# MLA attention fed from latents kept in SBUF, with projections between its products and its reciprocals moved to GpSimd

### What is the reference?

```python
# layernorm(x) goes in; B, S, NH, D_LATENT = 8, 4096, 16, 256; RoPE width 32
c_q = x @ W_DQ
Qc = (c_q @ W_UQ).reshape(B, S, N_HEADS, 64).transpose(0, 2, 1, 3)
Qr = rope((c_q @ W_QR).reshape(B, S, N_HEADS, 32).transpose(0, 2, 1, 3))
c_kv = x @ W_DKV
Kc = (c_kv @ W_UK).reshape(B, S, N_HEADS, 64).transpose(0, 2, 1, 3)
Kr = broadcast(rope((x @ W_KR)[:, None]))          # one for all heads
V = (c_kv @ W_UV).reshape(B, S, N_HEADS, 64).transpose(0, 2, 1, 3)
scores = clip(einsum('bhqd,bhkd->bhqk', [Qc, Qr], [Kc, Kr]), -80, 80)
weights = softmax(where(causal, scores, -inf) / sqrt(96))
x = x + (weights @ V) @ W_O
x = x + ffn(layernorm(x)); x = x + window_attention(layernorm(x)); x = x + ffn(layernorm(x))
```

### Which lines change?

- The latents of all tokens stay in SBUF (`ckv`, `cq`), and nothing of keys, values, queries or RoPE parts goes through DRAM. The first stage makes the latents, the RoPE key and the keys, queries and values of the first pair alone (values of two pairs). ScalarE copies all transposed tiles there.
- The keys, queries and values of pair p+1 are projected during pair p, between the attention's products, in banks 6 and 7, and VectorE brings them to SBUF.
- Queries of a head are one product of 128 rows: 64 of content, 32 and 32 of RoPE, multiplied by a table that holds ones, cos and sin; the keys hold the RoPE key twice, so that the score product of 128 rows adds both parts.
- There is one accumulator pair (banks 4 and 5). At a chunk's end VectorE copies it to SBUF; GpSimd raises the sums to the power -1 and multiplies. The value products lag 3 units instead of 2, with 6 `pt` buffers instead of 4.
- The FFN's weights and W_O are loaded during the last pair instead of at the start, and the first two chunks' inputs of the FFN stage before the attention's end.

```diff
-def a1_order(NC):
+def first_order(NC):
     order = [("T", 0, t) for t in range(4)]
     for c in range(NC):
-        order += [("LAT", c, i) for i in range(4)]
-        order += [("KR", c, 0)]
-        order += [("K", c, i) for i in range(8)]
-        order += [("V", c, i) for i in range(8)]
-        order += [("Q", c, i) for i in range(8)]
-        if c + 1 < NC:
-            order += [("T", c + 1, t) for t in range(4)]
-        order += [("QR", c, i) for i in range(8)]
+        turn = [[("T", c + 1, t)] if c + 1 < NC else [] for t in range(4)]
+        order += [("LAT", c, i) for i in range(4)] + [("KR", c, 0)] + turn[0] + turn[1]
+        order += [("K", c, 0)] + turn[2] + [("Q", c, 0)] + turn[3] + [("Q", c, 1), ("V", c, 0), ("V", c, 1)]
     return order
...
+def pair_sides(NC, p):
+    if p + 1 >= NP:
+        return {}
+    todo = []
+    for c in range(NC):
+        todo += [("K", c, 0), ("Q", c, 0), ("Q", c, 1)]
+        if p % 2:
+            todo += [("V", c, 0), ("V", c, 1)]
+    spots = [(c, 3) for c in range(NC)] * 2
+    more = [(c, u) for c in range(1, NC) for u in range(6, 4 * c + 4, 2)]
+    n = len(todo) - len(spots)
+    spots += [more[(2 * i + 1) * len(more) // (2 * n)] for i in range(n)]
+    sides = {}
+    for spot, unit in zip(sorted(spots), todo):
+        sides.setdefault(spot, []).append(unit)
+    return sides
...
-        put, _ = lay()
-        for w in ("wdkv", "wdq", "wkr", "wuk", "wuv", "wuq", "wqr"):
+        put, _ = lay(first)
+        ckv = put("ckv", 2 * 4096, BF16)
+        cq = put("cq", 2 * 4096, BF16)
+        KB = [[put("KB0%d" % h, 4096, BF16) for h in range(2)]]
+        QB = [[put("QB0%d" % h, 4096, BF16) for h in range(2)]]
+        VB = [put("VB0", 32 * 384, BF16)]
+        for w in ("wuk", "wuv", "wuq"):
             W[w] = put("W_" + w, WSH[w], BF16)
+        assert _[0] <= late, (_[0], late)
...
+        put, _ = lay(late)
+        VB.append(put("VB1", 32 * 384, BF16))
+        lnd_off = _[0]
+        lnd = put("lnd", 512, F32)
+        atn = [put("atn%d" % i, 512, BF16) for i in range(2)]
+        assert _[0] <= mid, _
+        put, _ = lay(mid)
+        KB.append([put("KB1%d" % h, 4096, BF16) for h in range(2)])
+        QB.append([put("QB1%d" % h, 4096, BF16) for h in range(2)])
+        pt = [put("pt%d" % i, 1024, BF16) for i in range(6)]
+        accs = [put("accs%d" % i, 1024, F32) for i in range(2)]
+        tab = put("tab_s", 4096, F32)
...
-            def load_pair(p, cs, name):
-                s = p % 2
-                for h in range(2):
-                    hd = 2 * p + h
-                    e.dma_start(out=KB[s][h][0:64, cs], in_=kD[p, h * 64:h * 64 + 64, cs]).then_inc(sem[name], 16)
-                    e.dma_start(out=QB[s][h][0:64, cs], in_=qD[p, h * 64:h * 64 + 64, cs]).then_inc(sem[name], 16)
-                    e.dma_start(out=QB[s][h][64:96, cs],
-                                in_=qrD[hd // 4, (hd % 4) * 32:(hd % 4) * 32 + 32, cs]).then_inc(sem[name], 16)
-                vs = slice(cs.start // 128 * 192, cs.stop // 128 * 192)
-                e.dma_start(out=VB[s][:, vs], in_=vD[p, :, vs]).then_inc(sem[name], 16)
...
+                for dst in (KB[0][0][96:128, cs], KB[0][1][64:96, cs], KB[0][1][96:128, cs]):
+                    e.dma_start(out=dst, in_=KB[0][0][64:96, cs]).then_inc(sem["kr_cp0"], 16)
+            for h in range(2):
+                for r in (64, 96):
+                    e.dma_start(out=KB[1][h][r:r + 32, 0:S], in_=KB[0][0][64:96, 0:S]).then_inc(sem["kr_cp1"], 16)
...
-                e.wait_ge(sem["atn_st%d" % b], 16 * len(range(b, NPC, 3)))
+            for n in range(NPC):
+                p, c = divmod(n, NC)
+                e.wait_ge(sem["atn_sb"], 2 * (n + 1))
+                e.dma_start(out=aD[p, :, c * 512:c * 512 + 512], in_=atn[n % 2][:]
+                            ).then_inc(sem["atn_st%d" % (n % 2)], 16)
+                if p == NP - 1 and 1 <= c <= 2:
+                    if c == 1:
+                        e.wait_ge(sem["pv_ps"], GP * (NP - 1))
+                    for b in range(2):
+                        e.wait_ge(sem["atn_st%d" % b], 16 * len(range(b, n, 2)))
+                    ffn_loads(0, c - 1, aD, xv)
+            e.wait_ge(sem["pv_ps"], G)
...
-            e.wait_ge(sem["kr_ld"], 64)
-            for g in range(G + 2):
+            side = 0
+            for g in range(G + LAG):
                 if g < G:
                     p, c, u, nk = A2U[g]
                     s = p % 2
                     if u == 0 and p == 0:
-                        e.wait_ge(sem["first_ld%d" % c], 7 * 16)
-                    elif u == 0 and c == 0:
-                        e.wait_ge(sem["pair_ld%d" % s], 7 * 16 * ((p + 1) // 2))
+                        e.wait_ge(sem["k0_sb"], c + 1)
+                        e.wait_ge(sem["q0_sb"], 2 * (c + 1))
+                        e.wait_ge(sem["kr_cp0"], 48 * NC)
+                    elif u == 0:
+                        e.wait_ge(sem["k_sb"], (p - 1) * NC + c + 1)
+                        e.wait_ge(sem["q_sb"], 2 * ((p - 1) * NC + c + 1))
+                        if p == 1 and c == 0:
+                            e.wait_ge(sem["kr_cp1"], 64)
                     if g >= 2:
                         e.wait_ge(sem["ex_sb"], g - 1)
                     o = max(0, u - 4 * c) * 128
@@ -609,18 +612,35 @@
                         ins = e.matmul(bank((g % 2) * 2 + h, o, 512), KB[s][h][:, u * 128:u * 128 + 128],
                                        QB[s][h][:, c * 512 + o:c * 512 + 512], start=True, stop=True)
                     ins.then_inc(sem["sc_ps"], 1)
-                if g >= 2:
-                    p, c, u, nk = A2U[g - 2]
-                    s = p % 2
+                    for kind, cc, i in SIDES[p].get((c, u), []):
+                        b = 6 + side % 2
+                        side += 1
+                        take(b)
+                        if kind == "K":
+                            keys(b, p + 1, cc).then_inc(sem["k_ps"], 1)
+                            drained[b] = ("k_sb", p * NC + cc + 1)
+                        elif kind == "Q":
+                            queries(b, 2 * (p + 1) + i, cc).then_inc(sem["q_ps"], 1)
+                            drained[b] = ("q_sb", 2 * (p * NC + cc) + i + 1)
+                        else:
+                            vals(b, (p + 1) // 2, cc, i).then_inc(sem["v_ps"], 1)
+                            drained[b] = ("v_sb", 2 * (p // 2 * NC + cc) + i + 1)
+                if g >= LAG:
+                    p, c, u, nk = A2U[g - LAG]
                     n = p * NC + c
-                    e.wait_ge(sem["pt_rdy"], g - 1)
-                    if u == 0 and n >= 2:
-                        e.wait_ge(sem["atn_sb"], 2 * (n - 1))
+                    e.wait_ge(sem["pt_rdy"], g - LAG + 1)
+                    if u == 0:
+                        if p < 2:
+                            e.wait_ge(sem["v0_sb"], 2 * (c + 1))
+                        else:
+                            e.wait_ge(sem["v_sb"], 2 * ((p // 2 - 1) * NC + c + 1))
+                        if n:
+                            e.wait_ge(sem["acc_sb"], n)
                     o = max(0, u - 4 * c) * 128
+                    vo = u * 384 + (p % 2) * 192
                     for h in range(2):
-                        ins = e.matmul(bank(4 + (n % 2) * 2 + h, o, 512),
-                                       VB[s][:, u * 192 + h * 64:u * 192 + h * 64 + 128],
-                                       pt[(g - 2) % 4][:, h * 512 + o:h * 512 + 512],
+                        ins = e.matmul(bank(4 + h, o, 512), VB[p // 2 % 2][:, vo + h * 64:vo + h * 64 + 128],
+                                       pt[(g - LAG) % 6][:, h * 512 + o:h * 512 + 512],
                                        start=(u == 0), stop=(u == nk - 1))
                     ins.then_inc(sem["pv_ps"], 1)
...
-                                 in_=psum[:, (g % 2) * 1024:(g % 2) * 1024 + 1024]
-                                 .rearrange("p (h j) -> p h j", h=2)[:, :, o:512],
-                                 func=AF.Exp, scale=SCL_MLA).then_inc(sem["ex_sb"], 1)
-                if g - 2 in ends:
-                    n = ends[g - 2]
-                    e.wait_ge(sem["pv_ps"], g - 1)
-                    if n >= 2:
-                        e.wait_ge(sem["atn_sb"], 2 * (n - 1))
-                    b0 = 4 + (n % 2) * 2
-                    e.activation(out=lnd[n % 2][0:64, :], in_=bank(b0, 0, 512, 64, 128), func=AF.Ln)
-                    e.activation(out=lnd[n % 2][64:128, :], in_=bank(b0 + 1, 0, 512, 0, 64),
-                                 func=AF.Ln).then_inc(sem["ln_sb"], 1)
-                    e.wait_ge(sem["ln_sb"], n + 1)
-                    e.activation(out=lnd[n % 2][:], in_=lnd[n % 2][:], func=AF.Exp,
-                                 scale=-1.0).then_inc(sem["rec_sb"], 1)
+                    e.wait_ge(sem["v0_ps"], c * 2 + i + 1)
+                    o = (c * 4 + i * 2) * 384
```

(177 more changed lines are left out.)

253 lines of the change are left out of this document (73 added, 180 removed).

### What does the profiler show before the change?

One profiled execution on the slowest core, in us unless ns is written; L12 is line 12 of the kernel. 1 busy time (PEld: TensorE's weight loads), 2 busy tenths in 40 slices (PEclk: granted clock), 3 DMA queues, 4 the chain that ended last, 5 costly groups with the idle time before them and its releaser, 6 DMA issues.

```text
span 3346.2 us, 52016 instructions; the slowest of 8 cores (3325.8 to 3346.2 us)
## 1 busy us (share of the span) xinstructions
PE 2912.6 (87%) x14624; PEld 1184.8 (35%) x14624; DVE 1615.7 (48%) x3504; ACT 2086.1 (62%) x2708; POOL 612.0 (18%) x937
## 2 busy tenths in 40 slices
PE   5697888888888888888699996899999999689999
PEld 2243222222222222222244443334444443234444
DVE  3363444444444444444344453366666665335443
ACT  2365889888889898889345544245555554334455
POOL 3241000000000000000122222023333222344441
PEclk9898999898989898999799998899999998599999
DMA  9987120202020202000333323011111101213231
GB/s 180 234 276 183 44 57 7 57 7 59 6 59 6 59 6 59 6 9 6 113 73 114 120 82 117 26 39 33 36 37 31 37 19 39 85 39 114 88 114 76
DMA packets 136606, 230.31 MB, mean 69 GB/s; under 512 B 44112, under 2 KB 101456, under 8 KB 133072
## 3 DMA queue, kind: packets, MB, share of 16 engines
q1 hardware_dynamic: 130576, 207.19, 19.9%
q0 software_dynamic: 5760, 19.79, 3.4%
HBM read 162.46 MB, written 84.15 MB: 74 GB/s over the span
## 4 chain that ended last, share of the span: by engine, by line
PE 58%; ACT 22%; DVE 8%; issue 7%; DMA 2%; SPq 2%; POOL 1%; ACTq 0%; DVEq 0%; POOLq 0%
ACT pt L890 18%; PE psum L643 7%; PE psum L676 7%; PE psum L666 7%; PE psum L621 5%; PE psum L609 4%; PE psum L743 3%; PE psum L724 3%; PE psum L808 3%; PE psum L733 2%; PE psum L769 2%; PE psum L765 2%; PE psum L655 2%; PE psum L787 2%; PE psum L791 2%
## 5 line engine op out<-in xcount | busy, mean ns | idle before, releaser
L890 ACT ACTIVATE pt<-psum 128x1024 bf16<-128x1024 f32 (+3 forms) x1152 | 1040.0, 952 | 179.2 <-PE psum L609 173.3
L609 PE MATMUL psum<-QB,KB 96*128 96x512 bf16 (+3 forms) x2304 | 688.6, 381 | 146.4 <-ACT pt L890 126.6
L621 PE MATMUL psum<-pt,VB 128*128 128x512 bf16 (+3 forms) x2304 | 687.4, 381 | 72.1 <-DVE pt L1079 37.6
L1072 DVE TENSOR_SCALAR pt<-pt 128x1024 bf16<-128x1024 bf16 x896 | 377.8, 427 | 527.5 <-ACT pt L890 525.8
L930 ACT ACTIVATE hid<-psum,b_s 128x512 bf16<-128x512 f32 x512 | 350.6, 690 | 341.3 <-PE psum L666 332.2
L1253 POOL TENSOR_TENSOR ve<-mv,cst_s 128x1 f32<-128x1 f32 x128 | 57.1, 446 | 2044.2 <-DVE mv L1010 2044.2
L1182 DVE TENSOR_REDUCE mx<-psum 128x1 f32<-128x384 f32 (+2 forms) x512 | 255.0, 539 | 232.0 <-PE psum L769 213.1
L609 PEld LDWEIGHTS psum<-QB,KB 96*128 96x128 bf16 x2304 | 191.5, 101 | 486.1 <-issue 428.8
L621 PEld LDWEIGHTS psum<-pt,VB 128*128 128x128 bf16 x2304 | 179.2, 100 | 479.4 <-issue 438.5
L992 ACT ACTIVATE pc<-psum 128x1024 bf16<-128x1024 f32 (+2 forms) x192 | 190.5, 992 | 200.3 <-PE psum L791 200.3
L666 PE MATMUL psum<-pl,W_v 128*128 128x512 bf16 x1024 | 304.2, 379 | 2.2 <-DVE pl L1126 2.2
(11 more groups left out here) (115 smaller groups left out, 3416.3 us busy)
## 6 DMA issues: line engine op xcount, KB each, us to landing
xa<-x SPq DMA_DIRECT2D x32, 512.0 KB, 8.3
att<-aD SPq DMA_DIRECT2D x16, 1024.0 KB, 6.0
xr<-x SPq DMA_DIRECT2D x32, 512.0 KB, 6.9
x2D<-xr SPq DMA_DIRECT2D x32, 512.0 KB, 2.8
xc<-x2D SPq DMA_DIRECT2D x32, 512.0 KB, 4.0
xr<-x2D SPq DMA_DIRECT2D x32, 512.0 KB, 6.9
out<-xr SPq DMA_DIRECT2D x32, 512.0 KB, 2.7
vD<-vst SPq DMA_DIRECT2D x32, 384.0 KB, 6.1
```

Of the source, the lines that this page charges most:

```text
L609: ins = e.matmul(bank((g % 2) * 2 + h, o, 512), KB[s][h][:, u * 128:u * 128 + 128], QB[s][h][:, c * 512 + o:c * 512 + 512], start=True, st ...
L621: ins = e.matmul(bank(4 + (n % 2) * 2 + h, o, 512), VB[s][:, u * 192 + h * 64:u * 192 + h * 64 + 128], pt[(g - 2) % 4][:, h * 512 + o:h * ...
L890: e.activation(out=pt[g % 4][:].rearrange("p (h j) -> p h j", h=2)[:, :, o:512], in_=psum[:, (g % 2) * 1024:(g % 2) * 1024 + 1024] .rearra ...
L1072: e.tensor_scalar(out=pg, in0=pg, scalar1=P_HI, scalar2=P_LO, op0=ALU.min, op1=ALU.max).then_inc(sem["pt_rdy"], 1)
```

### How fast was the old version?

| what | before |
| --- | --- |
| median of 3 runs | 3347.42 us |
| profiled execution, its own time | 3347.77 us |
| span of the profiled (slowest) core | 3346.2 us; cores 3325.8 to 3346.2 us |
| mean granted TensorE clock, dies | 0.939 and 0.937 |
| PE busy, share | 2912.6 us, 87% |
| ScalarE busy, share | 2086.1 us, 62% |
| VectorE busy, share | 1615.7 us, 48% |
| GpSimd busy, share | 612.0 us, 18% |

### Did it help?

The edit cost 283.6% of the run time.

| | us |
| --- | --- |
| before | 3347.18, median of 4 runs (3346.31 to 3349.7) |
| after | 12840.08, median of 4 runs (12832.5 to 12847.79) |
| ratio | 3.8356, 95% interval 3.829 to 3.8423 |

The kernel takes 3.8 times as long as before. These lines are from the page of the kernel after (core 1, span 12846.3 us): busy time of the engines, the busy tenths of GpSimd and the granted clock in 40 slices, the chain that ended last, and four groups of instructions.

What follows compares the result with a forecast made beforehand. ScalarE's exponentials, 1040 us busy, were taken to bound the attention. Savings of 195 us (attention), 85 (first stage) and 10 (earlier FFN loads) sum to 290: 3060 us, 3080 with stalls, range 3020 to 3340.

Steps and rivals of the forecast that it cites:

- the size of one power: GpSimd at chunk ends: 4 to 7 us per power of 512 columns, 10 to 16 us per chunk, hidden behind 18 us chunks.
- the strongest case against itself: GpSimd's power at 20 ns per column: 11 us each, 24 us per chunk, kernel near 3480 us; slower overall: chance 0.29.
- The buffering: Chunk ends: two accumulator copies as the only buffer if GpSimd's powers were slow, part of the 3480 us case.
- The first stage: Before the attention: 8 chunks at about 19 us instead of 32, less a delay by the memset; net gain 85 us.
- a memset of 22 us: GpSimd in the first stage: memset of 2 times 128x12288, about 22 us, holding ScalarE's first copy by some 15 us.
- The chunk ends: Attention: 64 ends cost about 280 us, 4.3 us each; attention expected at 1120 us, 195 us less.
- The low clock: Attention, behind TensorE's 1.67 us gap at chunk ends: products run slowly, so exponentials wait 0.84 us each.
- additional work "which has room": VectorE: some 160 us more work from the change, claimed to fit in its free time.
- The rest of the kernel: After the attention: earlier loads of the FFN stage give about 10 us.

### Why was the prediction wrong?

**The main cause.** The changed kernel raises the softmax sums to the power -1 on GpSimd, in 128 operations of 64 partitions by 512 columns. Each takes 81.9 us, together 10485 us, one after the other. With the operation alone replaced by a product, which leaves the reciprocals out, the kernel took 3183.3 us instead of 12840; with ScalarE's Exp(-Ln) put back, and every other part of the change kept, 3178.9 us, 0.949 of the time before (0.9471 to 0.9508); with the power alone put into the kernel before (VectorE copying the sums for it), 14075.6 us. The other engines' idle time after the change is the echo of it: the accumulators' copy on VectorE waited 9108 us for GpSimd, the score products came 9175 us late for ScalarE, and the mean granted clock was 0.60 (0.56 in the attention, where TensorE was busy for 1246 of 10227 us).

**The step that failed** is the size of one power. The prediction took 4 to 7 us for 512 columns, which would hide behind chunks of 18 us, and 20 ns per column, 11 us, as the strongest case against itself. One power took 81.9 us. The small sizes came from a power of one column that lasts 0.55 us where an addition of one column lasts 0.45. That row doesn't say how the excess of 0.1 us grows with the columns: all of it may recur for every one. Charged in full it gives 512 times 0.1, 51 us per power, 102 us per chunk and 6500 us for 64 chunks, a kernel of 8 ms or more, and neither the range nor the case against itself held it. The range, which ended at 3340 us, even left out that weaker case, put at 3480 us. The measured cost is higher yet, 0.159 us per column, the same for both bases, both exponents and both numbers of partitions that were tried: 1.63 us for 8 columns, 20.71 for 128, 81.9 for 512, in a quiet machine as in the attention. The difference of the two one-column rows hides it: without the price of its one column the power's 0.55 us leave some 0.39, and the addition's 0.45 leave some 0.44 (it grows by 1.6 ns per column to 1.27 us), so the power's fixed part is the smaller one, and the difference of 0.1 us is less than what a column costs.

The Trainium skill, GPSIMD Engine Reference, section 3.1, gives about 2.6 cycles of its 1.2 GHz clock per element for an ordinary operation with two inputs; it names no power. By that rate 512 columns come to an estimated 1.1 us. The traces are near it for the ordinary ones: the addition of 128x512 took 1.27 us, and the product of 64x512 with a broadcast column 1.03 us. The power is some 80 us above it, and the measurement decides.

**The buffering** was named rightly, as two copies that can't hide such an operation, but it is no second cause. GpSimd needs 167 us per chunk (two powers, two products of 1.26 us), 64 times 167 is 10.7 ms, and no number of buffers shortens that. The last 468 us of these lie behind the attention's last product, and TensorE does next to nothing in them (11 us busy): the layer norms of the next stage take their power of -0.5 from the same queue, and VectorE's first normalisation waited 325 us for it.

**The first stage** was forecast to be 85 us shorter: keys, values and queries of one pair instead of eight, and no way through DRAM, less a memset of 22 us. The first exponential starts at 217.6 us instead of 303.3, and the memsets took 20.6 us. The total is right; two terms of it were off and cancelled. ScalarE's first copy, held by the memsets, started at 65.1 us instead of 38.4, 27 us later and not 15. From one chunk's latents to the next's it was 18.7 us instead of 30.7 (19 and 32 in the forecast). From the last chunk's latents to the first exponential it was 12 us instead of 38, where the kernel before waits for the loads from DRAM, and this the sum did not have.

**The chunk ends.** The prediction read 280 us at 64 chunk ends from ScalarE's 1.9 us of Ln and Exp, TensorE's 1.67 us standstill and the low clock after it, and forecast 195 us back. With the power out of the way the attention takes 1237 to 1245 us instead of 1317, so 72 to 80 us came back. The low clock did go: between 400 and 1300 us it is 0.99 to 1.00 where it was 0.93. But it went even with Ln and Exp on ScalarE, where TensorE still waits 1.19 us at a typical end instead of 1.67. That the reciprocals kept the clock low is therefore not shown. Their place four units later, the shorter wait and the projections that fill TensorE's gaps (busy 268 of 300 us, 252 before) all came together, and no run separates them. The size was off by about 120 us, for two reasons. With Ln and Exp on ScalarE, its own 1.9 us per end stay (its busy time in the attention is 1146 us, as before, while its idle time fell from 168 to 91 us). Without them, its busy time falls to 1041 us, but the idle time rises to 205 us: VectorE, forecast at 160 us of additional work "which has room", is busy 914 us instead of 620. About 150 of the 294 us more are its clips and masks, which stretch when GpSimd runs its products (a clip of 768 columns from 0.36 to 1.42 us), and TensorE and ScalarE wait for them.

**The rest of the kernel** was forecast 10 us shorter by earlier loads. It is 8 to 10 us shorter in the two runs without the power (1716 and 1718 us after the attention instead of 1726). In the changed kernel itself it is 207 us longer on core 1, where the granted clock was 0.75 to 0.84 in the four stretches behind the attention; core 2, at 0.89 to 1.00 there, ended 231 us earlier, with 1707 us behind its last attention work. Why the clock differs between these cores is open; against 9500 us it is small.

### What carries over to other kernels?

Before work is moved to GpSimd, find a row of that very operation at the width that is wanted; the whole duration of a one-column operation is the upper end of its cost per column, and the range must hold that times the columns until a wider row says otherwise (here 0.55 us times 512, 282 us; 82 were measured). For reciprocals of a wide tile one operation to look at is VectorE's, 3.35 us for 512 columns here by itself, though no run had it in the attention; Ln and Exp on ScalarE from a copy, 1.9 us, placed some units later, gave the whole gain of 5%, with TensorE's wait for them down from 1.67 to 1.19 us. And where a change has many parts, one of them unmeasured, the unmeasured one can decide the outcome, however well the others are summed.

### What did the runs show of the hardware?

- GpSimd's power costs 0.159 us per column with 64 and with 128 partitions, 65 to 80 times the product for 512 columns (81.9 us against 1.03 to 1.26), the same for bases 1.0 and 1234.5, exponents -1 and -0.5, and a broadcast or a full tile.
- VectorE's bf16 clips and masks, which read and write SBUF only, take 0.28 us (masks), 0.36 and 0.43 us (clips of 768 and 1024 columns) when GpSimd stands or computes a power, and up to 1.5 us beside a product of GpSimd. VectorE's operations that read PSUM took 0.68 us beside such a product as without it. With four products per chunk the group of 1024-column clips is longer by 38%:

```profile
L1095 DVE TENSOR_SCALAR pt<-pt 128x1024 bf16<-128x1024 bf16 x894 | 506.4, 588 | 265.7 <-ACT pt L901 264.1
```

  This is 588 ns in the mean, in the run with the product for the power, against 427 in the kernel before, where GpSimd stood throughout the attention. The Trainium skill, GPSIMD Engine Reference, section 1, says that GpSimd shares its SBUF interfaces with VectorE and that the two contend when VectorE runs in a two-port mode or reads two SBUF inputs. The trace agrees for the masks, which read two SBUF tiles (0.28 us, up to 1.35 beside a product). For the clips no run shows in which mode they run. Beside powers, in the changed kernel, the masks took at most 0.29 us although GpSimd computed nearly all the time; why a power does not hold VectorE up and a product does is open.
